# One head's gathered sums replaced by a masked dense product

### What does this kernel compute?

```python
sim = einsum('pbnhd,pkhd->pbnhk', q, pk_keys)             # 2 x 64 keys for each head
scores, idx = top_k(sim, 16)                              # of each half
score = scores[0][..., :, None] + scores[1][..., None, :] # 16 x 16 sums
index = idx[0][..., :, None] + 64 * idx[1][..., None, :]
final_scores, pk_idx = top_k(score, 16)
final_indices = take_along_axis(index, pk_idx)
w = softmax(final_scores)
ind = final_indices + head * 4096                         # 4,096 table rows a head
k = einsum('bnhk,bnhkd->bnhd', w, keys_table[ind])
v = einsum('bnhk,bnhkd->bnhd', w, values_table[ind])
```

### Which lines change?

The eighth head is no longer gathered. For it the kernel builds the weights of all 4,096 rows of its table, zero at those that weren't picked, and multiplies them with the head's whole table, which is kept in SBUF. The 16 places that this frees in the gathers of seven tokens carry the seven heads of the eighth token: 99 gathers an image where there were 113.

```diff
-CHUNKS = [16] * 4 + [13, 12, 12, 12]
+RH = H - 1
+GP = RH * TOP
+LEND = 8
+NB = NK * NK // 128
+TILES = [t for t in range(T) if t % LEND != LEND - 1]
+CHUNKS = [14] * 4 + [11, 11, 11, 10]
...
-          L K L L K L K T L K T L K K T L K"""
+          L K L L K L K T L K T L K K T L K K K"""
...
# GpSimd, a gather for each token of TILES
-                    for t in range(STARTS[c], STARTS[c] + n):
+                    for j in range(STARTS[c], STARTS[c] + n):
+                        t = TILES[j]
                         g.indirect_dma_start(
-                            out=G[:, t, :], out_offset=None, in_=table,
+                            out=G[:, j, :], out_offset=None, in_=table,
...
# VectorE, keys: bf16 parts of exp(scores of the first half) (five operations over 113 x 64)
+                v.tensor_copy(e_parts[:, :, 1, :], e0).then_inc(*den_v.of("hi"))
+                v.tensor_tensor(e_rest[:, :, :], e0, e_parts[:, :, 1, :], ALU.subtract).then_inc(*den_v.of("rest"))
...
# VectorE, keys: the passes over the ranks, for 7 heads (113 x 1792 for 113 x 2048)
-                    v.tensor_tensor(hit[:, :, :], fa[:, q, :].unsqueeze(2).to_broadcast([T, H * TOP, TOP]),
+                    v.tensor_tensor(hit[:, :, :], fa[:, q, 0:GP].unsqueeze(2).to_broadcast([T, GP, TOP]),
...
# VectorE, keys, before the row numbers: how many picks each key takes part in
+                v.tensor_tensor(same_rank, fa[:, 0, GP:PAIRS].unsqueeze(1).to_broadcast([T, TOP, TOP]),
+                                W('iota16')[0:T].unsqueeze(2).to_broadcast([T, TOP, TOP]),
+                                ALU.is_equal).then_inc(*den_v.of("same_rank"))
+                v.tensor_reduce(rank_w[:, 0, :], same_rank, AX.X, ALU.add).then_inc(*den_v.of("count"))
+                v.tensor_tensor(same_key, topf[:, :, RH, :].unsqueeze(2).to_broadcast([T, 2, NK, TOP]),
+                                W('iota64')[0:T].unsqueeze(1).unsqueeze(3).to_broadcast([T, 2, NK, TOP]),
+                                ALU.is_equal).then_inc(*den_v.of("same_key"))
+                v.tensor_tensor(same_key, same_key, rank_w.unsqueeze(2).to_broadcast([T, 2, NK, TOP]),
+                                ALU.mult).then_inc(*den_v.of("ranked"))
+                v.tensor_reduce(counts[:, :, :], same_key, AX.X, ALU.add).then_inc(*den_v.of("counts"))
...
# VectorE, keys, after the row numbers: weights of the 4,096 rows, 8 x 2 passes over 128 x 452
+                for u in range(NB // 4):
+                    kept, e0s = dense_banks[u % 2]
+                    part = dense_w[:, 4 * u:4 * u + 4, :]
+                    v.wait_ge(*den_p.at(b, f"pair{u}"))
+                    v.scalar_tensor_tensor(out=part, in0=kept[:, 0:4 * T].rearrange("p (n t) -> p n t", n=4),
+                                           scalar=float(TOP), in1=e1T[:, :].unsqueeze(1).to_broadcast([128, 4, T]),
+                                           op0=ALU.is_gt, op1=ALU.mult).then_inc(*den_v.of(f"e1_{u}"))
+                    v.wait_ge(*den_v.at(b, f"e1_{u}"))
+                    v.tensor_tensor(part, part, e0s[:, 0:4 * T].rearrange("p (n t) -> p n t", n=4),
+                                    ALU.mult).then_inc(*den_v.of(f"w{u}"))
...
# TensorE, mixing: the first product waits for the last of these weights
-                    t.wait_ge(*key_v.at(b - 1, "spread"))
+                    t.wait_ge(*den_v.at(b - 1, f"w{NB // 4 - 1}"))
...
# TensorE, keys: lent places, two more transposes, then 8 groups of 8 bf16 products
+                for c in range(RH):
+                    o = LEND - 1 - c
+                    ins = mm(wide_bank[0:T, 0:2 * TOP].rearrange("t (v s) -> t v s", v=2), W('lend')[0:T, o:o + T],
+                             vals[:, :, c * TOP:(c + 1) * TOP], c == 0, c == RH - 1)
...
+                    for n in range(4):
+                        m = 4 * u + n
+                        i = 2 * m % (NK // 2)
+                        mm(kept[:, n * T:(n + 1) * T], pick_key[:, m, :], countsT[:, :])
+                        ins = mm(e0s[:, n * T:(n + 1) * T], pick_row[:, i:i + 2, :].rearrange("p i j -> p (i j)"),
+                                 partsT[:, 2 * m // (NK // 2), :])
...
# TensorE, lower sums, ahead of chunk 0: the dense product
+                        t.wait_ge(*den_v.at(b, f"w{NB // 4 - 1}"))
+                        for m in range(NB):
+                            ins = mm(dense_sum, dense_tab[:, m, :], dense_w[:, m, :], m == 0, m == NB - 1)
+                        ins.then_inc(*den_p.of("sum"))
```

More of the change, by code:

```diff
@@ L38 @@
 BANK_TOKENS = 512 // H
-CHUNKS = [16] * 4 + [13, 12, 12, 12]
+RH = H - 1
[4 more added lines that the diff above has]
+CHUNKS = [14] * 4 + [11, 11, 11, 10]
 STARTS = [sum(CHUNKS[:c]) for c in range(len(CHUNKS))]
-HALF = STARTS.index(BANK_TOKENS)
+HALF = STARTS.index(TILES.index(BANK_TOKENS))
 BUSY_TOKENS = 16
@@ L53 @@
         ('a_log', 2 * NS), ('skip_d', 2), ('pk_keys', 4 * 4 * NK), ('causal', T), ('iota16', TOP),
-        ('head_base', PAIRS), ('own_head', H), ('own_row', 2 * NS), ('wo', H * E)] + [(c, 1) for c in COLS]
+        ('iota64', NK), ('lend', T + LEND - 1), ('head_base', GP), ('own_head', H), ('own_row', 2 * NS), ('wo', H * E)] + [(c, 1) for c in COLS]
 SLIM = [('emb', DM), ('mean64', E), ('w_in', 2 * 2 * DM), ('w_dt', 2 * DM), ('merge', 2 * E),
@@ L187, in fused_embed_kernel @@
         gate = sb("gate", [128, 4, T])
-        act = sb("act", [128, 4, T])
+        act, qp = pre, gate
         xbc = sb("xbc", [128, 2, T])
@@ L192, in fused_embed_kernel @@
         dtp = sb("dtp", [128, 2, T])
-        dte = sb("dte", [128, 2, T])
         dtl = sb("dtl", [128, 2, T])
@@ L198, in fused_embed_kernel @@
         state = sb("state", [128, 2, NS, T])
-        yv = sb("yv", [128, 2, T])
-        oT = sb("oT", [64, 2, T])
+        yv, oT = dtx, nT
         h2T = sb("h2T", [64, 2, T])
         n2T = sb("n2T", [64, T])
-        qp = sb("qp", [128, 4, T])
         sims = sb("sims", [T, 2 * H, NK])
@@ L218, in fused_embed_kernel @@
         lo_b = sb("lo_b", [T, H * TOP], U32)
-        ranks = sb("ranks", [T, 2, H * TOP])
-        fb = sb("fb", [T, 2, H * TOP])
+        key_work = sb("key_work", [T, 4, PAIRS])
+        ranks, fb = key_work[:, 0:2, :], key_work[:, 2:4, :]
         late = sb("late", [T, H * TOP])
-        hit = spare[0:T, H * CAND:H * CAND + H * TOP * TOP].rearrange("t (c r) -> t c r", r=TOP)
-        found = sb("found", [T, 2, H * TOP])
-        flat = sb("flat", [T, H * TOP])
+        hits = spare[0:T, H * CAND:H * CAND + H * TOP * TOP]
+        hit = hits[:, 0:GP * TOP].rearrange("t (c r) -> t c r", r=TOP)
+        same_rank = hits[:, 0:TOP * TOP].rearrange("t (a s) -> t a s", s=TOP)
+        same_key = hits.rearrange("t (q k r) -> t q k r", q=2, r=TOP)
+        found = sb("found", [T, 2, GP])
+        flat = sb("flat", [T, GP])
+        vals = sb("vals", [T, 2, PAIRS])
         rows = sb("rows", [PAIRS, 2, T], I32)
@@ L229, in fused_embed_kernel @@
         wrec = sb("wrec", [T, H])
-        wts = sb("wts", [T, PAIRS])
         spread = sb("spread", [PAIRS, 2, T, H])
         qT = sb("qT", [64, 2, H, T])
-        G = sb("G", [PAIRS, T, KV])
+        top_less = sb("top_less", [T, 2])
+        e01 = sb("e01", [T, 2, NK])
+        e_rest = sb("e_rest", [T, 2, NK // 2])
+        e_parts = sb("e_parts", [T, 2, 4, NK // 2], BF16)
+        e1n = sb("e1n", [T, 2, NK])
+        counts = sb("counts", [T, 2, NK])
+        ident_bf = sb("ident_bf", [128, 128], BF16)
+        pick_key = sb("pick_key", [128, NB, 128], BF16)
+        pick_row = sb("pick_row", [128, 2 * NS, NK], BF16)
+        partsT = sb("partsT", [128, 2, T], BF16)
+        countsT = sb("countsT", [128, T], BF16)
+        e1T = sb("e1T", [128, T])
+        dense_w = sb("dense_w", [128, NB, T])
+        dense_tab = sb("dense_tab", [128, NB, KV])
+        G = sb("G", [PAIRS, len(TILES), KV])
         kvT = sb("kvT", [KV, H, T])
-        vw = sb("vw", [T, H, E])
-        att = sb("att", [T, H, T])
-        attT = sb("attT", [T, H, T])
+        vw = key_work[:, :, :].rearrange("t a b -> t (a b)").rearrange("t (h e) -> t h e", h=H)
+        att = sims[:, :, :].rearrange("t g k -> t (g k)")[:, 0:H * T].rearrange("t (h j) -> t h j", h=H)
+        attT = left[:, :, :].rearrange("t g k -> t (g k)")[:, 0:H * T].rearrange("t (h j) -> t h j", h=H)
         rsum = sb("rsum", [T, H])
@@ L246, in fused_embed_kernel @@
         decay_bank = [mix_bank, wide_bank]
+        dense_banks = [(row_bank[0], row_bank[1]), (mix_bank, wide_bank)]
         def decay_of(g):
@@ L252, in decay_cols @@
             return decay_of(g)[:, :, 0:1]
+        rank_w = row_bank[1][0:T, 2 * PAIRS:2 * PAIRS + 2 * TOP].rearrange("t (q r) -> t q r", q=2)
+        dense_sum = head_bank[1][:, 392:392 + T]
         rmax = head_bank[1][0:T, 496:496 + H]
@@ L259, in fused_embed_kernel @@
         weights_in = sem("weights_in")
+        dense_in = sem("dense_in")
+        setup_g = sem("setup_g")
         x_in = [sem(f"x_in{p}") for p in range(2)]
```

(180 more changed lines are left out.)

### What did one profiled run look like?

How to read it: one execution, slowest core, us unless ns; L and a number is a source line. 1 busy time by engine, 2 the same in 40 slices (tenths; PEclk the granted TensorE clock), 3 DMA queues, 4 the chain that set the end, 5 groups by cost and what they waited for, 6 DMA issues and landing times.

```text
span 9269.2 us, 126292 instructions
## 1 busy us (share of the span) xinstructions
PE 6264.1 (68%) x37248; PEld 5638.7 (61%) x37248; DVE 5158.6 (56%) x19847; ACT 2672.4 (29%) x6787; POOL 6860.5 (74%) x7236
## 2 busy tenths in 40 slices
PE   5766676676666666766766767667667666676664
PEld 4666665665666665656656656656566566566654
DVE  4565555555555655555555556555555555555551
ACT  3223233232232232322322322323223223233220
POOL 1777777777777777777777777777777777777776
PEclk7666666666666666667666666666666666666665
DMA  1212212122112122111211211211212212111111
GB/s 34 54 54 55 55 54 55 54 55 55 54 55 55 54 55 55 54 55 54 55 55 54 55 55 54 55 55 54 55 54 55 55 54 55 55 54 55 54 53 47
DMA packets 258040, 498.71 MB, mean 54 GB/s; under 512 B 133280, under 2 KB 141472, under 8 KB 257184
## 3 DMA queue, kind: packets, MB, share of 16 engines
q0 software_dynamic: 231424, 474.42, 18.6%
q1 hardware_dynamic: 18656, 13.92, 0.6%
q10 hardware_dynamic: 7296, 1.85, 0.1%
HBM read 487.86 MB, written 1.85 MB: 53 GB/s over the span
## 4 chain that ended last, share of the span: by engine, by line
POOL 68%; issue 23%; PE 5%; DVE 3%; ACT 1%; DMA 0%; POOLq 0%; DVEq 0%; ACTq 0%; SPq 0%
POOL G L368 68%; PE head_bank L912 2%; PE wide_bank L912 1%; PE text_bank L912 1%; PE row_bank L912 1%; DVE state L506 1%; DVE topi L582 0%; DVE left L569 0%; DVE topi L581 0%; DMA G<-table,rows 0%; DVE topv L563 0%; DVE topv L575 0%; PE mix_bank L912 0%; PE head_bank L1136 0%; POOLq L365 0%
## 5 line engine op out<-in xcount | busy, mean ns | idle before, releaser
L368 POOL DMA_INDIRECT G<-table,rows x7232 | 6860.3, 949 | 2380.1 <-issue 2197.7
L912 PE MATMUL head_bank<-spread,G 128*128 128x128 f32 x14464 | 2455.8, 343 | 1447.4 <-DMA G<-table,rows 1446.9
L912 PEld LDWEIGHTS head_bank<-spread,G 128*128 128x128 f32 x14464 | 2351.0, 256 | 1506.9 <-issue 1496.4
L912 PE MATMUL row_bank<-bc_parts,own_row 128*128 128x113 bf16 x4096 | 520.9, 294 | 432.7 <-DVE state L516 317.5
L912 PEld LDWEIGHTS row_bank<-bc_parts,own_row 128*128 128x128 bf16 x4096 | 362.4, 138 | 568.9 <-DVE state L516 394.5
L912 PE MATMUL text_bank<-hid,wide 128*128 128x77 f32 x2048 | 401.8, 358 | 274.9 <-ACT hid L764 274.9
L912 PEld LDWEIGHTS text_bank<-hid,wide 128*128 128x128 f32 x2048 | 355.8, 262 | 320.7 <-ACT hid L764 320.7
L869 ACT ACTIVATE kvT<-head_bank 128x512 f32<-128x512 f32 (+1 forms) x128 | 70.6, 552 | 1550.7 <-PE head_bank L912 1550.7
L912 PE MATMUL wide_bank<-state,wide 128*128 128x113 f32 x4096 | 512.9, 289 | 0.0
L912 PEld LDWEIGHTS wide_bank<-state,wide 128*128 128x128 f32 x4096 | 507.5, 207 | 0.0
L532 DVE TENSOR_TENSOR state<-state,row_bank 128x452 f32<-128x452 f32 x512 | 296.7, 621 | 308.1 <-PE row_bank L912 305.7
(11 more groups left out here) (174 smaller groups left out, 10504.4 us busy)
## 6 DMA issues: line engine op xcount, KB each, us to landing
G<-table,rows POOLq DMA_INDIRECT x7232, 2.5
xin<-patches SPq DMA_DIRECT2D x64, 108.0 KB, 2.4
wide<-wide_w SPq DMA_DIRECT2D x1, 3677.0 KB, 12.2
tok_i<-tokens SPq DMA_DIRECT2D x64, 38.5 KB, 2.9
fused<-res ACTq DMA_DIRECT2D x64, 28.2 KB
slim<-slim_w SPq DMA_DIRECT2D x1, 528.5 KB, 14.9
```

Of the source, the lines that this page charges most:

```text
L368: g.indirect_dma_start(out=G[:, t, :], out_offset=None, in_=table, in_offset=bass.IndirectOffsetOnAxis(ap=rows[:, p, t:t + 1], axis=0)).th ...
L912: return t.matmul(o, lhsT, rhs, start=start, stop=stop)
```

### How fast was the old version?

| | before |
|---|---|
| time, median of 3 | 9270.15 us (9269.48 to 9272.09) |
| the profiled execution's own time | 9271.08 us |
| its span | 9269.2 us |
| mean granted TensorE clock | 0.673 |
| GpSimd busy | 6860.5 us (74%) |
| TensorE busy (matmul) | 6264.1 us (68%) |
| VectorE busy | 5158.6 us (56%) |
| ScalarE busy | 2672.4 us (29%) |
| chain that ended last | GpSimd 68%, issue 23%, TensorE 5%, VectorE 3%, ScalarE 1% |

### Faster or slower?

The kernel now needs 1.6% more time.

| | before | after |
|---|---|---|
| time, median of 4 runs each | 9271.0 us | 9415.39 us (9403.64 to 9431.26) |
| ratio | | 1.0157, 95% interval 1.0139 to 1.0175 |
| the profiled execution's own time and span | 9271.08, 9269.2 us | 9421.62, 9419.8 us |
| one turn (mean over 63 turns) | 141.25 us | 144.08 us |
| GpSimd waits for row numbers after the first image | 0.0 us | 1,268 us |

The kernel became 1.6% slower, by 144 us. A turn is the work on one image; its mean length is worked out from the first and the last cast of row numbers on VectorE: 175.8 and 9074.7 us before, 190.5 and 9267.6 us after. The wait of 1,268 us is 1433.8 us in all less the first one of 165.9.

The account below looks back on a forecast made before the run. The prediction took the serial VectorE and TensorE chain as the new bound: 129 + 18 + 3 - 4 = 146 us an image, 4.5 more than before, times 64 is 290 us, so 9,560 us, between 9,250 and 9,830.

Parts of the forecast that it names:

- The bound moves from GpSimd to VectorE and TensorE: Whole turn: with 99 tokens the gathers, 124.0 us an image, no longer set the end; the VectorE and TensorE chain does.
- Earlier rows give back 12.4 us of VectorE's idle time: VectorE's idle stretches behind TensorE's waits for gathered rows vanish: the old chain falls from 141.5 to about 129 us.
- some 4 us elsewhere: Three fewer tokens among the late sums, and matmuls moving under VectorE's passes, return about 4 us an image.
- VectorE's new work costs 18 us: Per image: counting passes with two small ones 7.8, sixteen weight passes 10, small operations 2, shrunken passes -1.7 us.
- The dense product ahead of the text stage costs 3 us: TensorE's 32 dense products stand ahead of the text stage that VectorE needs next: 3 us an image allowed.
- 4.5 us: Predicted growth of an image's time, to 146 us; times 64 images it gives 290 us more for the run.
- The strongest way to the other side: TensorE, denser, keeps the high clock into the mixing stage: 10 us less an image, about 8,930 us; chance of faster 0.25.

### Why was the prediction right, and where it was off?

The forecast was 9,560 us (9,250 to 9,830), slower; measured were 9,415 us.

*The main cause.* The change does free the gathers: the kernel before with 99 gathers an image instead of 113, and nothing else, took 8,217 us, 1,055 less than before. But at 125.0 us a turn that kernel is already limited mainly by the serial chain of VectorE and TensorE (the gathers need 124.0 us, and GpSimd has 12% of the chain that ended last), and the eighth head's weights are computed on that same chain. VectorE's busy time rises from 5,158 us in that kernel to 6,236 us with the whole change, 16.8 us an image, and the turn from 125.0 to 144.1 us. VectorE's idle time absorbs none of this: span less busy time is 3,060 us with fewer gathers alone and 3,183 us with the whole change. So 1,055 us are won and 1,199 us are spent, and of these 1,078 us are VectorE's new work. Two parts of it were taken out one at a time: with one of the eight weight groups the kernel took 8,853 us, 562 us less, and with the counting passes cut to an eighth 9,161 us, 255 us less.

*The bound moves from GpSimd to VectorE and TensorE: right.* GpSimd's share of the chain fell from 68% to 1%, and it waits for row numbers about 20 us an image.

*Earlier rows give back 12.4 us of VectorE's idle time, and some 4 us elsewhere, so that the old chain would need 125 us: right.* VectorE's idle time before the text step `sq` fell from 728 to 252 us with fewer gathers alone, and before the row numbers from 339 us (319 of them in the second line below, the rest behind another product) to none, together 12.7 us an image. The lines of before, then the one of the kernel with fewer gathers alone (engine, tile, releaser: us in total, times, longest):

```profile
DVE sq L439 <- ACT rstd L740: 728.1, 193, 10.3
DVE rows L679 <- PE mix_bank L1082: 318.8, 59, 18.3
...
DVE sq L442 <- ACT rstd L743: 252.0, 132, 2.6
```

VectorE's idle time as a whole fell from 4,111 to 3,060 us; the 235 us beyond those two, 3.7 us an image, are smaller waits, most of them for TensorE. The turn was 125.04 us.

*VectorE's new work costs 18 us: right in size.* 16.8 us an image is the added busy time. The three counting passes took 2.29 us each, and a group of two passes 1.20 us. Leaving out seven of the eight groups brought 562 us, close to 64 x 8.4 = 540. Cutting the three counting passes to an eighth brought 255 of 360 us, mainly since 2.1 us an image of TensorE's and ScalarE's work, hidden under them so far, then became a wait. The Trainium skill, "VectorE: DVE Perf Modes", section on the TRN2 errata, gives an fp32 `tensor_tensor` add of N elements (N + 151) / 0.96 ns, 2,291 ns for 2,048. The trace agrees: the two `tensor_tensor` passes over 2,048 elements that count, a compare and a product, took 2,292 and 2,286 ns on average.

*The dense product ahead of the text stage costs 3 us: the mis-sized term.* With 31 of its 32 products left out the kernel took 9,351 us, 64 us less, and the turn was 1.1 us shorter. VectorE needs what stands behind the dense product only later, and has work of its own in the key stage until then. Where the dense product ran at the full clock all the time (7.4 us, 43 of 64 turns), that work covers it and it costs nothing; in the 20 turns in which it began at the lower clock and took about 10.3 us, VectorE waited about 3.4 us. The allowance of 3 us was thus near the cost of a slow turn and put on all of them.

*What the sum left out.* The terms as measured, 125.0 + 16.8 + 1.1, give 142.9 us, and the turn was 144.1 us. Another wait of VectorE accounts for 0.55 us of the rest, 35.2 us in 64 turns before the first of the weight passes; the remaining 0.6 us stay open. The terms that were set too high thus hid one that was left out.

*From the turn to the time: a second, smaller error.* I multiplied 4.5 us by 64. The turn grew by 2.83 us, 178 us over 63 turns; the start took 15 us more, and the stretch from the last row numbers to the end 42 us less (152 instead of 195 us): 151 us together, the difference of the two spans. Of the 146 us by which the forecast was too high, about 107 come from the turn and the rest from this step.

*The strongest way to the other side, that a denser TensorE keeps its high clock into the mixing stage: it did not happen.* The mean granted clock went from 0.673 to 0.665. Stretches of after in one turn: length, busy time of TensorE, its weight loads, VectorE, ScalarE and GpSimd, then the granted clock, the share of the DMA engines and GB/s.

```profile
4700.00:4710.00 10.00, 7.67 (x46) 6.93 (x45) 5.65 (x11) 6.50 (x25) 7.55 (x8) 0.50 0.19 52
4710.00:4720.00 10.00, 6.24 (x41) 4.91 (x40) 8.53 (x15) 3.62 (x13) 7.55 (x8) 0.50 0.19 52
...
4760.00:4770.00 10.00, 8.94 (x81) 8.79 (x80) 9.80 (x97) 1.79 (x5) 7.55 (x8) 1.00 0.20 55
```

The scans of the mixing stage in one turn of before, in the same columns:

```profile
4720.00:4730.00 10.00, 4.50 (x30) 3.24 (x29) 9.68 (x18) 5.98 (x21) 7.54 (x8) 0.50 0.20 54
```

In the turn shown the dense product and the row products behind it run at 2.4 GHz. But the scans (4700 to 4720 us), where TensorE waits for VectorE, are granted 1.2 GHz as before.

### What carries over to other kernels?

Relieving the busiest engine is worth at most the distance to the next chain. Here that was 1,055 us, from 141 us a turn to 125; the chain behind the gathers needs about 125 us where 99 gathers need 124, so work put on that chain lengthened the turn almost in full. Before moving work off an engine, ask which engine the replacement runs on, and whether that one stands on the next chain; here the dense product itself cost 64 us, while VectorE's passes that prepare its operand took most of the 1,199 us, more than the gathers that they saved. When several small pieces run hidden under a long one, shortening the long one returns less than its own time: the next wait appears at once.

### What did the runs show of the hardware that was not expected?

Nothing in the gathers was a surprise: one took 949 ns on average before and 948 to 952 ns in the changed kernels. What surprised was how little the 32 fp32 products cost, and that the clock decided it: 7.4 us of TensorE time and no wait of VectorE in the 43 turns in which the granted clock was 1.00 throughout them, about 10.3 us and a wait of about 3.4 us in the 20 turns in which it was 0.5 at first and 0.70 to 0.72 on average; over all turns, 1.1 us of the turn.
